# Moving the next image's offset convolution, and the order of keys, queries and values, in an eight-image attention kernel

## The edit

Three edits in the second half's stretch. First, `start` moves: the group norm's last step to hook 35, both halves of the offset convolution to hook 37, one behind the other, and VectorE's reading of them to hooks 39 and 40. As step 6 now stands ahead of the current image's `tokA` sum, it waits for `tok1`, because `xn` is still being read. Second, the second half projects its keys before its queries; the first four energies need only the first half's queries, so attention 2 waits for three of the four parts, and for the fourth at tile 4. Third, attention 2 waits for the values ahead of its first `weigh` and no longer ahead of its first energy.

```diff
-START_AT = [9, 11, 22, 32, 33, 36, 39, 39, 39, 44, 47, 49, 50, 51, 54, 55, 56, 58, 59, 59, 62, 63, 66, 66, 67, 68, 71, 72, 73, 73, 74]
+START_AT = [9, 11, 22, 32, 33, 34, 35, 37, 39, 40, 47, 49, 50, 51, 54, 55, 56, 58, 59, 59, 62, 63, 66, 66, 67, 68, 71, 72, 73, 73, 74]
...
-                elif step in (8, 9):
-                    h = step - 8
-                    if h == 0:
-                        pe.wait_ge(sem("gn0_xn"), at(m, 1, 1))
-                    bank = SHARED[image(m), "off", h]
-                    claim(bank)
+                elif step == 7:
+                    pe.wait_ge(sem("gn0_xn"), at(m, 1, 1))
+                    for h in range(2):
+                        bank = SHARED[image(m), "off", h]
+                        claim(bank)
...
-                    half_product("1", const("wq2"), tnTF, h, "proj2")
+                    half_product("1", const(("wq2", "wk2")[h]), tnTF, h, "proj2")
...
-                    half_product("10"[h], const("wk2"), tnTF, h, "proj2")
+                    half_product("10"[h], const(("wk2", "wq2")[h]), tnTF, h, "proj2")
...
-                    pe.wait_ge(sem("qk2_kept"), at(m, 4, 4))
-                    pe.wait_ge(sem("v2_kept"), at(m, 2, 2))
+                    pe.wait_ge(sem("qk2_kept"), at(m, 4, 3))
...
+                    if a and j == 0:
+                        pe.wait_ge(sem("v2_kept"), at(m, 2, 2))
                     pe.wait_ge(sem("probT_kept"), inst(m, a, 2 * NT, 2 * j + 2))
...
+                        if a and j == NT // 2:
+                            pe.wait_ge(sem("qk2_kept"), at(m, 4, 4))
                         claim(str(j % 2))
...
-                elif step in (9, 18):
+                elif step in (9, 19):
+                    n = step // 19
+                    half_out(m, "10"[n], qT, n, "proj2", at(m, 4, 3 * n + 1), "qk2_kept", bias=bqs[:, 0:1], scale=float(C) ** -0.5)
+                elif step in (11, 18):
                     n = step // 18
-                    half_out(m, "1", qT, n, "proj2", at(m, 4, 2 * n + 1), "qk2_kept", bias=bqs[:, 0:1], scale=float(C) ** -0.5)
-                elif step in (11, 19):
-                    n = step // 19
-                    half_out(m, "10"[n], kT, n, "proj2", at(m, 4, 2 * n + 2), "qk2_kept", bias=const("bk2"))
+                    half_out(m, "1", kT, n, "proj2", at(m, 4, n + 2), "qk2_kept", bias=const("bk2"))
...
+                if step == 6 and later(at(m, 1, 0)):
+
+                    dve.wait_ge(sem("tok1"), at(m, 2, 0))
```

More of the change, by code:

```diff
@@ L198, in claims @@
             yield "gn0", step // 2 - 1
-        if step in (8, 9):
-            yield "off", step - 8
+        if step == 7:
+            yield "off", 0
+            yield "off", 1
         if SPREAD_AT <= step < SPREAD_AT + 2 * HATS:
@@ L900, in start @@
                     group(m, "S", "gn0", SHARED[image(m), "gn0", step // 2 - 1], step // 2 - 1)
-                elif step in (8, 9):
-                    h = step - 8
-                    if h == 0:
-                        pe.wait_ge(sem("gn0_xn"), at(m, 1, 1))
-                    bank = SHARED[image(m), "off", h]
-                    claim(bank)
[L908 to L912, removed]
+                elif step == 7:
[3 more added lines that the diff above has]
+                        claim(bank)
+                        for ky in range(3):
+                            last = pe.matmul(psum[bank][0:96, :], const("offw")[:, ky * 96:(ky + 1) * 96],
+                                             xrows[:, HW * ky + 512 * h:HW * ky + 512 * h + 512],
+                                             start=(ky == 0), stop=(ky == 2))
+                        last.then_inc(sem("off_ready"), 1)
                 elif SPREAD_AT <= step < SPREAD_AT + 2 * HATS:
```

## The computation

```python
x = x + deform_conv2d(_gn(x), offset_w, offset_b, weight, bias)   # offsets: a 3x3 convolution, 18 channels
x = x + attention_1(_gn(x))                                       # 16-wide queries and keys, projection Wo
t = _to_tokens(x)                                                 # 1024 tokens of 128 channels
t = t + attention_2(_ln_t(t))                                     # softmax(q k / sqrt(128) + log_bias) v
t = t + experts_2(_ln_t(t))                                       # top 2 of 8 experts, 256 hidden
t = t + linear_attention_3(_ln_t(t))
t = t + experts_3(_ln_t(t))
```

## Baseline

| | |
|---|---|
| time of three launches, median | 2330.2 us (2320.06 to 2333.6) |
| time of the profiled launch | 2326.01 us |
| its span, first to last instruction | 2324.2 us |
| TensorE matmuls busy | 1879.3 us, 81% of the span |
| VectorE busy | 1492.3 us, 64% |
| ScalarE busy | 1039.7 us, 45% |
| GpSimd busy | 558.3 us, 24% |
| granted TensorE clock, mean | 0.908 of full speed |

### Profiler output for the unedited kernel

How to read it: one execution, slowest core, us unless ns; L and a number is a source line. 1 busy time by engine, 2 the same in 40 slices (tenths; PEclk the granted TensorE clock), 3 DMA queues, 4 the chain that set the end, 5 groups by cost and what they waited for, 6 DMA issues and landing times.

```text
span 2324.2 us, 35883 instructions
## 1 busy us (share of the span) xinstructions
PE 1879.3 (81%) x10992; PEld 1487.5 (64%) x10992; DVE 1492.3 (64%) x3449; ACT 1039.7 (45%) x1773; POOL 558.3 (24%) x535
## 2 busy tenths in 40 slices
PE   4877869787888878887888878887888878859849
PEld 1655648565766667675766667665767668756736
DVE  2355645767657875678657875677757775685363
ACT  3133317521846245741746345741747326534323
POOL 0000030213231423233230423233140432232130
PEclk7889989987999989998999989998899979979969
DMA  7900674157455946578455956567455945531510
GB/s 260 218 11 18 160 201 123 60 133 195 132 153 155 196 151 174 155 166 204 136 157 150 199 153 174 159 159 188 139 164 148 193 143 161 168 105 58 149 31 10
DMA packets 259912, 337.51 MB, mean 145 GB/s; under 512 B 29552, under 2 KB 191840, under 8 KB 259424
## 3 DMA queue, kind: packets, MB, share of 16 engines
q1 hardware_dynamic: 243648, 297.70, 48.4%
q0 software_dynamic: 14336, 29.39, 4.5%
q10 hardware_dynamic: 1696, 7.66, 0.8%
HBM read 267.56 MB, written 67.08 MB: 144 GB/s over the span
## 4 chain that ended last, share of the span: by engine, by line
PE 33%; issue 19%; DVE 16%; ACT 9%; DMA 6%; DVEq 5%; SPq 5%; POOL 5%; ACTq 3%; POOLq 0%
PE pair L948 5%; PE pair L1067 4%; POOL gotten L808 3%; PE pair L935 3%; ACT L1433 2%; PE pair L861 2%; DVE dist L1642 2%; PE pair L1115 2%; PE pair L1235 2%; PE pair L1160 2%; DMA dist<-hats 2%; PE pair L1225 2%; ACT hidden_sb L1433 2%; ACT L1405 2%; PE pair L881 2%
## 5 line engine op out<-in xcount | busy, mean ns | idle before, releaser
L948 PE MATMUL pair<-dist,thirds 128*128 128x256 f32 (+6 forms) x1440 | 297.5, 358 | 60.6 <-DVE dist L1642 54.2
L948 PEld LDWEIGHTS pair<-dist,thirds 128*128 128x128 f32 x1440 | 257.7, 204 | 110.3 <-DVE dist L1642 57.8
L1067 PE MATMUL pair<-vt,dist 128*128 128x128 f32 x2048 | 269.2, 288 | 32.4 <-DVEq L1745 30.5
L1067 PEld LDWEIGHTS pair<-vt,dist 128*128 128x128 f32 x2048 | 254.8, 202 | 54.4 <-DVEq L1745 47.0
L808 POOL DMA_INDIRECT gotten<-ys,row x224 | 229.4, 1024 | 130.5 <-issue 65.8
L1433 ACT ACTIVATE hidden_sb<-pair,wring 128x128 f32<-128x128 f32 x644 | 184.8, 368 | 157.9 <-PE pair L1115 152.6
L1642 DVE TENSOR_TENSOR dist<-dist,prob 128x1024 f32<-128x1024 f32 x144 | 173.9, 1223 | 90.1 <-DMA prob<-hats 41.8
L1115 PE MATMUL pair<-turned_sb,wring 128*128 128x128 f32 x1288 | 184.4, 287 | 36.2 <-DVEq L1796 17.4
L1115 PEld LDWEIGHTS pair<-turned_sb,wring 128*128 128x128 f32 x1288 | 166.7, 199 | 73.2 <-DVEq L1796 37.5
L796 POOL DMA_INDIRECT xs<-tnB,row x112 | 109.1, 974 | 319.3 <-DVEq L1927 286.8
L1751 DVE TENSOR_REDUCE nmax<-pair 128x1 f32<-128x1024 f32 x128 | 156.6, 1224 | 40.0 <-PE pair L1075 29.3
(11 more groups left out here) (256 smaller groups left out, 3141.9 us busy)
## 6 DMA issues: line engine op xcount, KB each, us to landing
dist<-hats SPq DMA_DIRECT2D x576, 128.0 KB, 4.5
wring<-wa SPq DMA_DIRECT2D x161, 321.0 KB, 3.4
wring<-wb SPq DMA_DIRECT2D x161, 321.0 KB, 3.6
prob<-hats SPq DMA_DIRECT2D x288, 128.0 KB
hats<-dist SPq DMA_DIRECT2D x40, 512.0 KB, 4.0
ys<-by SPq DMA_DIRECT2D x70, 256.0 KB, 2.5
blocks_sb<-xs SPq DMA_DIRECT2D x28, 512.0 KB, 7.0
blocks_sb<-xs SPq DMA_DIRECT2D x14, 448.0 KB, 8.1
```

Of the source, the lines that this page charges most:

```text
L948: last = pe.matmul(pair[0][:, a:b], z[k // 3 % 2][:, c, k % 3, :], rhs(a, b), start=bank not in opened, stop=final, skip_group_check=True)
L1067: last = pe.matmul(psum[bank][:, 0:P], prT[j % 2][:, t, :], vt[:, t, :], start=(t == 0), stop=(t == NT - 1))
```

## Timing with the edit

The edit saved 1.7% of the run time.

The changed kernel takes 2288.78 us (median of 4 launches, 2279.85 to 2294.58) against 2328.43 for the kernel before, measured along with it (4 launches, 2320.06 to 2333.6). The ratio is 0.9829, 95% interval 0.9800 to 0.9858: 39.7 us less. The profiled launch took 2279.85, the quickest of its four; its span is 2278.0, its mean granted clock 0.925 against 0.908.

The account below looks back on a forecast made before the run. TensorE and VectorE were taken to bound the kernel in turn. Gains of 32 + 5.2 + 2.5 = 39.7 us off the profiled 2326.0 gave 2286.3; allowing for that launch lying 4.2 below the median, the forecast was 2288, range 2272 to 2312.

Parts of the forecast that it names:

- The points ahead of the norm: VectorE's two instructions for the next image, moved ahead of the norm, shift everything behind them by 1.08 us.
- The convolution in the gap: TensorE's gap before the token transposes shrinks from 4.1 to 0.3 us; both halves take 5.14 us at full clock.
- The rival of a falling clock: TensorE starts the convolution at 1.2 GHz: 2300 us, or 2319 if both halves run slow; chance 0.10.
- the slower one with 1.2 GHz up to the energy: TensorE stays at 1.2 GHz from the convolution to the first energy: 2356 us; chance of 2342 or more 0.06.
- What is next late: Behind the token transposes, experts' first transposes wait for blocks landing at about 1188.8; VectorE's copy comes 4.7 us earlier.
- The second half's place: Removing the convolution's second half from ahead of the first energy frees 2.57 us; with the copy, 7.3 us earlier.
- The ring of weights: Waiting for experts' weights takes 0.8 us off the gain, leaving 6.5 per image in images 2 to 6, 32 in all.
- Images 0 and 1: Without such experts, image 0 gains 5.2 us; image 1, limited by its last gather, 2.5, between 0.2 and 4.7.
- Keys and values: Keys ahead of queries and values awaited later cost at nothing; bound 0 to 0.7 us in images 0 and 1.
- The gathers as pace: GpSimd's gathers pace the period, so TensorE arrives early and waits: 2330 to 2337 us; chance of 2322 to 2337 0.12.
- The periods: Sign of the forecast: periods 0 to 6 each shorter by 2 to 7 us, the tail unchanged.
- the low end of its range: 2272 us: no ring wait, blocks landing before VectorE is free, image 1 whole; gain 48.7 off the quickest launch, 2320.06.

Follow-up runs that it names:

- the fourth experiment: Kernel before, convolution at its old place, four idle matmuls put into the gap of the second half's norm: 2325.89 us, ratio 0.9982.
- the last experiment: Changed kernel with the experts' fourth pair of products queued behind the second energy instead of ahead of it: 2283.08 us, ratio 0.9793.
- the second experiment: Kernel before with only the keys' and the values' order edits, convolution at its old hooks: 2330.07 us, ratio 1.0001.
- the third experiment: Changed kernel with the convolution's second half and VectorE's reading of it back at hook 44, ahead of the first energy: 2309.5 us, ratio 0.9901.

## Looking back

### Why the prediction was right

2288 was forecast, 2288.8 measured. The mechanism was right: the convolution filled the gap at full clock, left its old places, and most of what that freed reached the settling. That the number agrees to 0.8 us is luck: four launches of the changed kernel lie 14.7 us apart, and some terms missed in opposite ways. Step by step:

*The points ahead of the norm* cost 0.98 (1156.49 less 1155.51), forecast 1.08.

*The convolution in the gap*: twelve records in 5.39 us at a clock of 1.00, transposes behind them at once (forecast 5.14, and transposes within 0.5). The rival of a falling clock did not occur, nor the slower one with 1.2 GHz up to the energy. For the first stood the rule of the Trainium skill ("TensorE: Matmul & The Clock Gate", Part 4) that transposes don't count as busy for the clock. The clock was 1.00 in the 10.6 us ahead, but only 8 of the 69 instructions there are transposes (L896, 1.3 of 9.7 us). So these rows hardly bear on the rule, less than the prediction had it; no run isolates it.

*What is next late*: the forecast wait of about 1 us for blocks did not appear. The first transfer, issued at 1156.34, landed after 5.6 us, not 7.2 as in the earlier trace rows, so L1104 starts at 1162.30 without a wait. VectorE's reading of the first half became the limit: from 1161.45 for 2.31, the very duration taken from the earlier trace rows, to the copy at 1163.76. That is 8.25 behind the stage's start; before it was 13.53. So 5.28 earlier where 4.7 was forecast, and the first energy came 16.13 behind `tok1`, under the 16.5 to 17.5 that was to show the forecast right.

*The second half's place* gives 2.57 as forecast: 5.28 + 2.57 = 7.85, the whole difference between 23.98 and 16.13. The experiments split it otherwise, with a like sum: half the convolution at the old place costs 2.6 to 3.2 at the first energy even at full clock, and the clock alone gives 2.1 to 2.3. In images with 23.98 before, the fourth experiment's 21.68 at full clock splits the 7.85 into 2.30 for the clock and 5.55 for the place of the two halves (21.68 less 16.13).

*The ring of weights* (`wring`, the buffers that the experts' weights are loaded into) holds TensorE 0.80 us at L1118 (0.8 forecast). At the settling 6.8 is left in image 4, 6.3 to 6.8 in images 2 to 6, 33 in all (forecast 6.5 each, 32): 1.05 less than at the first energy in image 4, where 0.8 was taken off. That the ring is the cause is not shown, and the last experiment speaks against it: with that wait gone the settling hardly moved. So this term had about the right size for a reason that did not hold; what takes the 1.05 stays open.

*Images 0 and 1*: 5.2 (15.74 less 10.56) and, at the settling, 2.7 (30.33 less 27.65); forecast 5.2 and 2.5. In image 1 gathered data set the end, as forecast; but 2.5 was the middle between 0.2 and 4.7, and that 2.7 came out so near is luck.

The sum at these places is 33 + 5.2 + 2.7 = 41 against a forecast 39.7 and a measured 39.7.

*Keys and values* were costed at nothing, and no run can tell them from nothing in the total. The reason given was wrong in part: the claim of bank "0" doesn't hold the first energy. In image 0 that energy follows the values' product (200.09, 1.16 long) at 201.08 with no idle time shown. And the two edits are worth 1.05 us there (10.63 less 9.58), more than my bound of 0.7.

*The gathers as pace* (the chain of waits) fell: time left the stretch and the chain still names them, at 36.1%. But their margin shrank. The last gather ends 5.07 us ahead of the settling now (1188.36 to 1193.43), 10.28 before.

*The periods* were to be 2 to 7 us shorter and the tail unchanged. In the profiled launches the distances between the second halves' `tokA` shrank by 3.3, 10.2, 6.9, 6.6, 6.9, 7.8 and 10.2, image 0's `tokA` came 2.7 later, and the tail grew by 3. The surplus lies outside the stage, and part of it is a difference between launches: the second experiment's kernel, whose convolution is at its old place, has period 0 longer by 3.9 and period 1 shorter by 3.9 than the kernel before in its launch. In period 1 the clock differs: the first row is the kernel before, the second, in a fence of its own, the changed one, at the same distance from the stage's start.

```profile
488.05:498.05 10.00, 8.96 (x24) 6.26 (x24) 5.40 (x21) 1.04 (x2) 3.33 (x2) 0.50 0.35 76
```

```profile
486.51:496.51 10.00, 10.00 (x49) 7.27 (x48) 8.87 (x16) 4.79 (x7) 1.75 (x1) 1.00 0.69 162
```

The two spans differ by 46.2 us and the medians by 39.7. The other 6.5 is where the profiled launches lie: the changed kernel's was its quickest, 8.9 below its median, that of before 2.4 below. A slip in the prediction changes nothing: the low end of its range works out at 2271.4 (2320.06 less 48.7), not 2272.

### What to carry to other kernels

Look for a stretch in which the main line stands alone with a chain of small steps on other engines, and put independent work of the next item exactly there, ahead of the chain's product in the queue; what it costs at its old place, read from the timeline, was here nearly the whole gain (7.85 us at the first energy, of which 6.3 to 6.8 reached the settling). Fill the gap wholly: in the third experiment half of it left TensorE a shorter gap, and the granted clock behind it fell in six of seven images. Here a long share of the chain of waits was no bound, since its user came later without idling; but its margin went from 10.28 to 5.07 us, so a second gain of this size might meet it.

### What was not expected of the hardware

In the third experiment a gap of 1.96 us behind 2.82 us of full-speed work was followed, from 5 to 12 us behind `tokA`, by a granted clock of 0.76 in images 2, 4 and 5 and by 1.00 in image 6 of the same launch. And low-clock stretches move: keeping the clock at 1.00 in one place (2.1 to 2.3 us gained in each of five images) left the total 0.18% faster, while in three of them 0.50 turned up some 100 us later, at places that had 1.00 before. A forecast that adds up clock gains place by place can be off by most of its sum: the fourth experiment's was to gain 15 us and gained about 3.
